# A gated delta-rule stage: where Pool's additions, the values' SiLU, the norm products and the convolution steps stand in the iteration

## The edit

Five things are moved; the arithmetic stays. Pool's decay additions for the next head, its squares and its bias now stand behind the end of the 16-row inverse. ScalarE activates both value features of the next head at the end of the iteration before, with the chunk-1 squares behind them. TensorE's query-norm products go from the tail to between the first and the second products of the 64-row level, the key-norm products to between the first and the second products of the 32-row level, and the last two projections from behind the two chunks of the first 32-row products to behind chunk 0 of the second 32-row (6) and of the first 64-row products (7). Three convolution steps (6 to 8) go between the 32- and 64-row results, and the rest move up in the tail. PSUM banks are dealt out anew (`WB`, `XB`, `DB`, `OB`, `SB`, `QB`), with waits to match.

```diff
--- before.py
+++ after.py
@@ -300,7 +300,8 @@
         N_X, N_T = 14, 8
         X_AT = [[4, 8], [10, 12], [13, 14]]
         T_AT = [[3, 6], [7, 8]]
-        WB, XB = [0, 4], [2, 6]
+        WB, XB = [6, 4], [0, 2]
+        DB, OB = [6, 4, 0, 2], [1, 3, 5, 7]
         CSTEPS = CONV_T * PAD
         N_INV = 2 * BLK
         KB = [0, 2]
@@ -309,7 +310,7 @@
         ZB = [6, 4, 0, 2]
         YB = [3, 5, 7, 1]
         FB = ZB + YB
-        SB, QB = 5, [1, 3]
+        SB, QB = 3, [5, 7]
 
         def heads(eng, body):
 
@@ -457,12 +458,13 @@
                 if not last:
                     pool.wait_ge(kw_done, i * VPK + VPK)
                     pool.wait_ge(pr_done, i * NG + NG)
+                    pool.wait_ge(inv_step, i * N_INV + N_INV)
                     decays(i + 1)
                     squares(i + 1)
                     biases(i + 1)
                 for g, (v, c) in enumerate(GC):
 
-                    pool.wait_ge(sqo_done, i * NG + g + 1)
+                    pool.wait_ge(sqo_done, (i + 1) * NG + g + 1)
                     if g:
                         pool.wait_ge(sq_added, i * NG + g)
                     pool.tensor_tensor(sqsum[:, :, c, :], sqsum[:, :, c, :], sqo[:, g, :, :], ALU.add
@@ -533,6 +535,7 @@
                 for v in range(VPK):
                     act.activation(eg[:, v, :, :], gb[:, v, 1, :, :], ACT.Exp).then_inc(eg_done, 1)
 
+            act.sem_inc(sqo_done, NG)
             copy_projected(0, range(2 * CONV_T))
             silu(0, 0)
             silu(0, 1)
@@ -541,11 +544,10 @@
             exponents(0, 1)
             query_norms(0)
             row_exponents(0)
+            silu(0, 2)
+            silu(0, 3)
 
             def body(i, last):
-                silu(i, 2)
-                silu(i, 3)
-
                 act.wait_ge(n_done, i * NG + NG)
                 for k in range(NBLK // 2, NBLK):
                     blocks_out(act, k)
@@ -585,30 +587,34 @@
                     copy_projected(i + 1, range(4, 6))
                 for c in range(CH):
                     negate(2 + c, w32[:, half_units(c), :], units(c, 2 * BLK))
-                    if not last:
-                        copy_projected(i + 1, [6 + c])
-                for c in range(CH):
-                    negate(4 + c, w64[P // 2:, half_units(c), :], units(c, P // 2)[P // 2:])
                 if not last:
+                    copy_projected(i + 1, [6])
+                negate(4, w64[P // 2:, half_units(0), :], units(0, P // 2)[P // 2:])
+                if not last:
+                    copy_projected(i + 1, [7])
                     silu(i + 1, 1)
+                negate(5, w64[P // 2:, half_units(1), :], units(1, P // 2)[P // 2:])
+                if not last:
                     log_norms(i + 1)
                     exponents(i + 1, 0)
+                    query_norms(i + 1)
                 for v in range(VPK):
                     act.wait_ge(s1_mm, i * VPK + v + 1)
-                    act.copy(s1[:, v, :, :].rearrange("p b n -> p (b n)"), ps[:, 2 * v, :]).then_inc(s1_done, 1)
+                    act.copy(s1[:, v, :, :].rearrange("p b n -> p (b n)"), ps[:, DB[v], :]).then_inc(s1_done, 1)
 
                 def square_outputs(chunk):
                     for g, (v, c) in enumerate(GC):
                         if c == chunk:
                             act.wait_ge(h_done, (i + 1) * NG + g + 1)
-                            act.activation(sqo[:, g, :, :].rearrange("p b n -> p (b n)"), ps[:, 2 * g + 1, :],
+                            act.activation(sqo[:, g, :, :].rearrange("p b n -> p (b n)"), ps[:, OB[g], :],
                                            ACT.Square).then_inc(sqo_done, 1)
 
                 square_outputs(0)
                 if not last:
                     exponents(i + 1, 1)
-                    query_norms(i + 1)
                     row_exponents(i + 1)
+                    silu(i + 1, 2)
+                    silu(i + 1, 3)
                 square_outputs(1)
 
             heads(act, body)
@@ -640,6 +646,7 @@
 
             def query_norms(n):
                 pe.wait_ge(sq_done, n * 2 + 2)
+                pe.wait_ge(proj_copied, n * 4 * CONV_T + 14)
                 for half in range(2):
                     pe.matmul(ps[:, QB[half], :], ones, raw[:, 1, 2 * half:2 * half + 2, PAD:], start=True, stop=True
                               ).then_inc(norm_mm, 1)
@@ -691,6 +698,7 @@
                 pe.wait_ge(silu_done, i * CONV_T + CONV_T)
                 pe.wait_ge(h_done, i * NG + NG)
                 for g, (v, c) in enumerate(GC):
+                    pe.wait_ge(sqo_done, i * NG + g + 1)
                     for b in range(B):
                         mm = pe.transpose(ps[:, VB[g], b * P:(b + 1) * P], act_t[:, 2 + v, feat_cols(b, c)], ident)
                     mm.then_inc(vt_mm, 1)
@@ -726,7 +734,7 @@
                     pe.wait_ge(w_in, (i + 1) * 16 + 16)
                     for j in range(4):
                         project_next(j)
-                    pe.wait_ge(proj_copied, (i + 1) * 4 * CONV_T + 2 * CONV_T)
+                    pe.wait_ge(proj_copied, (i + 1) * 4 * CONV_T + CONV_T)
                 else:
                     pe.wait_ge(z_done, i * 2 * VPK + 2 * VPK)
                 pe.wait_ge(t16_in, i * 8 * NBLK + 8 * NBLK)
@@ -738,6 +746,8 @@
                                        t16[:, u, :], start=True, stop=True)
                     mm.then_inc(w_mm, 1)
                 project_next(4)
+                if not last:
+                    pe.wait_ge(proj_copied, (i + 1) * 4 * CONV_T + 2 * CONV_T)
                 pe.wait_ge(ubd_in, i * 8 * NBLK + 8 * NBLK)
                 for c in range(CH):
                     pe.wait_ge(w_done, i * N_W + c + 1)
@@ -758,7 +768,9 @@
                                            n[a:a + 32, u // B, u % B, a + 32:a + 64], tt[a:a + 32, u, 0:32],
                                            start=True, stop=True)
                     mm.then_inc(w_mm, 1)
-                    project_next(6 + c)
+                if not last:
+                    pe.wait_ge(proj_copied, (i + 1) * 4 * CONV_T + 3 * CONV_T)
+                    key_norms(i + 1)
                 for c in range(CH):
                     pe.wait_ge(w_done, i * N_W + 2 + c + 1)
                     pe.wait_ge(x_done, i * N_X + X_AT[0][c])
@@ -769,9 +781,8 @@
                             mm = pe.matmul(ps[a:a + 32, XB[c], k * 32:(k + 1) * 32], w32[a + 32:a + 64, u, :],
                                            u128[a + 32:a + 64, u, a + 32:a + 64], start=True, stop=True)
                     mm.then_inc(x_mm, 1)
-                if not last:
-                    pe.wait_ge(proj_copied, (i + 1) * 4 * CONV_T + 3 * CONV_T)
-                    key_norms(i + 1)
+                    if c == 0:
+                        project_next(6)
                 for c in range(CH):
                     pe.wait_ge(tt_done, i * N_T + T_AT[1][c])
                     pe.sem_inc(w_seen, 1)
@@ -780,6 +791,10 @@
                         mm = pe.matmul(ps[64:, WB[c], k * 64:(k + 1) * 64], n[0:64, u // B, u % B, 64:],
                                        tt[0:64, u, :], start=True, stop=True)
                     mm.then_inc(w_mm, 1)
+                    if c == 0:
+                        project_next(7)
+                if not last:
+                    query_norms(i + 1)
                 for c in range(CH):
                     pe.wait_ge(w_done, i * N_W + 4 + c + 1)
                     pe.wait_ge(x_done, i * N_X + X_AT[1][c])
@@ -793,21 +808,22 @@
                 pe.wait_ge(x_done, i * N_X + X_AT[2][0])
                 for g in range(VPK):
                     for b in range(B):
-                        mm = pe.matmul(ps[:, 2 * g, b * P:(b + 1) * P], u128[:, g * B + b, :], vtok[:, g, b, :],
+                        mm = pe.matmul(ps[:, DB[g], b * P:(b + 1) * P], u128[:, g * B + b, :], vtok[:, g, b, :],
                                          start=True, stop=True)
                     mm.then_inc(dl_mm, 1)
                 if last:
                     pe.wait_ge(y_done, i * 4 + 4)
                 else:
                     pe.wait_ge(proj_copied, (i + 1) * 4 * CONV_T + 4 * CONV_T)
+                    pe.wait_ge(lnk_done, i + 2)
                 for g in range(VPK):
                     pe.wait_ge(dl_done, i * NG + g + 1)
...
                 if not last:
-                    pe.wait_ge(sqo_done, i * NG + VPK)
-                    query_norms(i + 1)
-                    pe.wait_ge(lnk_done, i + 2)
+                    pe.wait_ge(lnq_done, (i + 1) * 2 + 2)
                 for v in range(VPK):
                     g = VPK + v
...
             heads(pe, body)
             pe.wait_ge(wo_in, NKH * 16 + 16)
             pe.wait_ge(h_done, (NKH + 1) * NG)
-            pe.wait_ge(sqo_done, NKH * NG)
+            pe.wait_ge(sqo_done, (NKH + 1) * NG)
             output(NKH)
 
             pe.wait_ge(sq_added, NKH * NG)
@@ -991,23 +1005,24 @@
```

(26 more changed lines are left out.)

## What the kernel has to compute

```python
q, k, v, z = split(x @ W_qkvz);  b, a = split(x @ W_ba)
q, k, v = silu(causal_conv4(q, k, v))          # depthwise, 4 taps
beta = sigmoid(b);  g = -exp(A_log) * softplus(a + dt_bias)
q, k = l2norm(q), l2norm(k)                    # each key head serves two value heads
for t in range(256):
    state = state * exp(g[t])
    delta = beta[t] * (v[t] - k[t] @ state)
    state = state + outer(k[t], delta)
    o[t] = q[t] @ state
out = (rmsnorm(o) * (1 + norm_w) * silu(z)) @ W_out
x = layernorm(x + out)                         # five more sublayers follow
```

## Baseline

| what | value |
|---|---|
| profiled execution, its own time | 1873.99 us |
| its span | 1872.2 us |
| mean granted TensorE clock | 0.88 |
| TensorE busy | 1613.1 us (86%) |
| VectorE busy | 1154.6 us (62%) |
| ScalarE busy | 842.9 us (45%) |
| Pool busy | 393.9 us (21%) |
| copy and tap product of one projected half, mean | 588 and 694 ns |
| one iteration near the middle (707.11 to 778.79 us) | 71.68 us |

### Profiler output for the unedited kernel

The page is one execution under the profiler, slowest core; times in us unless marked ns, Lnnn a source line. Parts: engine busy times, 40 slices in busy tenths (PEclk is TensorE's granted clock), DMA queues, the critical chain, the costliest instruction groups (busy, mean ns, idle before and its releaser), DMA issues. The chain is left out here.

```text
span 1872.2 us, 32460 instructions
## 1 busy us (share of the span) xinstructions
PE 1613.1 (86%) x11226; PEld 1229.2 (66%) x11226; DVE 1154.6 (62%) x2648; ACT 842.9 (45%) x1882; POOL 393.9 (21%) x326
## 2 busy tenths in 40 slices
PE   6799999999999999999999998777578989888863
PEld 3576776776876876876776767746457757755542
DVE  4767877778778678778778677532233323366674
ACT  3554554554554554545645644121115534635531
POOL 3312322312313223223213212170010110021000
PEclk8789989889889889889889899788779999988886
DMA  2112102112112112112012021000300000020001
GB/s 89 46 18 62 45 16 62 39 22 62 39 22 62 39 22 62 39 22 62 24 37 58 9 56 23 1 34 12 145 1 1 0 0 0 0 82 1 1 1 70
DMA packets 125035, 65.03 MB, mean 35 GB/s; under 512 B 107168, under 2 KB 112416, under 8 KB 122176
## 3 DMA queue, kind: packets, MB, share of 16 engines
q1 hardware_dynamic: 89888, 61.33, 11.1%
q10 hardware_dynamic: 35104, 3.15, 1.4%
HBM read 56.98 MB, written 7.47 MB: 34 GB/s over the span
## 5 line engine op out<-in xcount | busy, mean ns | idle before, releaser
L903 DVE SCALAR_TENSOR_TENSOR d_act_t<-d_raw,d_taps,d_act_t 128x1024 f32<-128x1024 f32 x192 | 255.6, 1339 | 5.8 <-ACT d_act_t L496 2.4
L629 PE MATMUL d_ps<-x_feat,d_w 128*128 128x512 f32 x512 | 243.1, 614 | 1.0 <-DVE d_g_rows L877 1.0
L629 PEld LDWEIGHTS d_ps<-x_feat,d_w 128*128 128x128 f32 x512 | 93.7, 192 | 99.5 <-issue 95.0
L436 POOL TENSOR_TENSOR d_raw<-d_act_t 128x1024 f32<-128x1024 f32 x32 | 62.5, 1954 | 437.9 <-ACT d_act_t L501 437.9
L468 POOL TENSOR_TENSOR d_sqsum<-d_sqsum,d_sqo 128x512 f32<-128x512 f32 x64 | 89.6, 1401 | 268.8 <-ACT d_sqo L604 266.2
L493 ACT COPY d_raw<-d_ps 128x512 f32<-128x512 f32 x128 | 75.2, 588 | 132.6 <-PE d_ps L629 130.6
L673 PE MATMUL d_ps<-d_wo,d_dl 128*128 128x256 f32 x544 | 120.3, 379 | 1.6 <-ACT d_sqo L604 1.6
L561 ACT ACTIVATE d_sz<-d_ps 128x512 f32<-128x512 f32 x64 | 40.0, 625 | 178.5 <-PE d_ps L629 178.5
L629 PE MATMUL d_ps<-x_feat,d_wz 128*128 128x512 f32 x256 | 119.0, 598 | 0.0
L673 PEld LDWEIGHTS d_ps<-d_wo,d_dl 128*128 128x128 f32 x544 | 103.3, 190 | 22.6 <-issue 8.9
L430 POOL TENSOR_TENSOR d_e<-d_gb,d_future 128x512 f32<-128x512 f32 x64 | 82.4, 1318 | 163.1 <-DMA d_gb<-d_rows 149.4
(11 more groups left out here) (294 smaller groups left out, 3624.1 us busy)
## 6 DMA issues: line engine op xcount, KB each, us to landing
d_gb<-d_rows SPq DMA_DIRECT2D x16, 1024.0 KB, 5.3
d_w<-in_w SPq DMA_DIRECT2D x16, 512.0 KB, 3.4
d_wo<-in_wout SPq DMA_DIRECT2D x17, 256.0 KB, 2.8
d_wz<-in_wz SPq DMA_DIRECT2D x16, 256.0 KB, 2.8
d_blocks_u<-d_inv SPq DMA_DIRECT2D x16, 256.0 KB, 2.0
d_nblk<-d_blocks_n SPq DMA_DIRECT2D x16, 128.0 KB, 2.0
d_u<-d_blocks_u SPq DMA_DIRECT2D x128, 16.0 KB, 2.4
m_wqn<-in_m_wqn SPq DMA_DIRECT2D x1, 2048.0 KB, 9.6
```

The costliest lines, as they stand in the source:

```text
L629: last = pe.matmul(out, weights[:, k, f * P:(f + 1) * P], x.feat[:, k, half * 512:(half + 1) * 512], start=k == 0, stop=k == KT - 1)
L903: dve.scalar_tensor_tensor(acc, raw[:, f, :, k:k + S], taps[:, f * TAPS + k:f * TAPS + k + 1], acc, ALU.mult, ALU.add).then_inc(conv_step, 1)
```

## Expected

TensorE was taken to set the pace of a 71.7 us iteration. A gain of 5.5 us less 2.4 us lost nets 3.1 us in each of 15 iterations, 46 us: 1879 - 46 is 1833 us, range 1785 to 1870.

## Timing with the edit

The kernel now needs 3.8% more time.

The changed kernel takes 1946.99 us (median of four, 1939.82 to 1954.45) against 1874.66 us for the kernel before on the same chip: ratio 1.0385, 95% interval 1.0329 to 1.0441, slower. The profiled execution took 1954.45 us, span 1952.6 us, mean granted clock 0.861 (before 0.88). From the start of the first to the end of the last key-query products of the 16 iterations, divided by 15, an iteration takes 77.0 us, before 71.7 us (the last products themselves are 0.1 us of each): the 5.3 us more, 15 times, are the whole difference of the spans.

The account below looks back on a forecast made before the run.

Parts of the forecast that it names:

- The SiLU one iteration ahead: Before the value transposes: TensorE's wait for ScalarE goes, 2.6 us, and 16 transposes leave half clock, 1.4 us more.
- Pool's additions behind the inverse: In the 16-row inverse: moving the additions ends it 4 us sooner, and TensorE's 1.5 us wait before the 16-row products goes.
- the term for the levels: 32- and 64-row levels: outputs 3.1 us later, plus 1.7 for half-clock norm products; less 1.9 and 0.6 in the tail, 2.4 lost.
- The stand for the squares: Between the 64-row products: a 4.3 us chain with under 1 us of products to fill it, so TensorE stands some 3.4 us.
- the 2 us between the 32-row products: A TensorE stand of about 2 us that the moved projections leave there, helping part of the half clock remain.
- norm products at half clock: Query-norm products between the 64-row products: half clock makes the levels' outputs 1.7 us later.
- its harm to wide products: Part of the half clock around 756 to 766 us remains; wide products caught by it cost what is saved elsewhere.
- The tail: End of an iteration: gets back the norm products' 1.9 us and 0.6 us more.
- the early gains: Up to the first 16-row products: SiLU ahead, faster transposes and the sooner inverse together gain 5.5 us per iteration.
- The strongest way to the other side: From the 32-row level, clock low over both projections and norms: 5 to 6 us instead of 2.4, ending near 1885 us.

## Afterwards

### Why the prediction was wrong

It said 46 us faster, 1833 us; the change made the kernel 72 us slower, 1947 against 1875 us. The sign was missed. In what follows the levels are the 32- and 64-row steps by which TensorE joins the inverse, and the tail is all behind them in an iteration.

**The main cause.** In TensorE's list the query-norm products were put between the two products of the 64-row level, only 1.1 us of products behind the last projection whose copies, SiLU and squares they need. That chain takes 4.1 us behind the projection, and TensorE stands idle for 3.2 us of them in each iteration. The granted clock, which has come back to 2.4 GHz from a first stretch at 1.2 GHz, falls again within the stand, and the norm products (3.8 us instead of 1.9) and part of the 64-row products run at half speed. Time at half clock rises from 13.2 to 20.0 us per iteration. With the wait alone taken away (the products read squares that are ready) the kernel takes 1839.0 us, 108 us less, of which the wait's own length is 48. With the wait kept and a useless projection put ahead of it, it takes 1880.4 us, 67 us less, and is at half clock for 7.7 us per iteration. So the stand is paid a little more than twice: once as time, once and a quarter through the clock.

**It needs both moves.** With only the two projections and the key norms put back, the stand is still 2.7 us long and the kernel takes 1825.3 us; with only the norms put back 1850.6 us; with both 1825.1 us. With the projections and key norms put back, the iteration has one stretch at half clock (7.3 us), over the stand and the norm products (3.8 us instead of 1.9). It costs no more than the one that comes with both put back (10.2 us), which lies over the last 64-row products (3.6 us instead of 2.1) and the value products (3.8 us instead of 2.1). In the changed kernel a first stretch, begun at the 32-row level behind the 2.0 us for which TensorE stands for transposes, has already caught the key norms (3.6 us instead of 1.95) and a projection (3.8 us instead of 2.0), and the stand for the squares starts a second. That a first stretch makes the second dear is read from the traces; that the loss needs both moves is shown by the runs.

**Step by step.** The SiLU one iteration ahead was to save 2.6 us of waiting and 1.4 us of slow transposes: right, both are gone, the 16 transposes take 1.91 instead of 3.39 us. Pool's additions behind the inverse were to end it 4 us sooner and save 1.5 us: right, the inverse takes 8.0 us instead of 12.0 and the wait is gone. Together 5.5 us were forecast, 4.8 us came up to the first 16-row products.

The step that failed is the term for the levels. The stand for the squares was foreseen (3.4 us forecast, 3.2 measured), and so were the 2 us between the 32-row products (2.0). But the outputs of the levels were to come 3.1 us later by the new order and 1.7 us by norm products at half clock, 4.8 us together. Measured from the first 16-row products to the first value products, they come 12.7 us later (34.7 us in the mean, 31.9 to 36.6, instead of 22.0). Both parts are too small. The two stands and the norm products moved in are by the forecast's own numbers 3.4 + 2 + 1.9 = 7.3 us (measured 7.1), and it does not say what brings them down to 3.1. The rest, 5.6 us, goes with the clock. It was taken to be half for no longer than before, with its harm to wide products balanced by what is saved elsewhere; in the iteration shown, whose value products come 14.2 us later, the norm products lose 1.9 us by it, the key norms 1.6, and the two projections 1.8 and 1.1. The tail was to give back 1.9 + 0.6 = 2.5 us, and gave 2.7 (14.7 instead of 17.4). So levels and tail lost 10 us per iteration where 2.4 were forecast (the terms as given add to 2.3), and the 4.8 us of the early gains could not pay for it.

The strongest way to the other side, a low clock from the 32-row level over the projections and the norms, was the right mechanism. It was put at 5 to 6 us and about 1885 us, so even it ended within 1% of the kernel before; slower by over 1% had a chance of 0.04.

**The clock's price.** Between the changed kernel and the one with the stand filled by useless work, 12.3 us less at half clock made an iteration 5.0 us shorter: 0.4 us per us. Without the wait for the squares the same price gives 11.4 x 0.4 + 3.2 = 7.8 us, and 7.7 us were measured. The same price stands inside single kernels, where no edit differs: with the norms alone put back, iterations with 3.4 us at half clock take 68.0 to 68.3 us and those with 13.7 take 72.1 to 72.2; in the changed kernel those with 10.2 take 73.0 and 73.4, and those with 23.9 take 77.7 to 78.8. The Trainium skill, TensorE: Matmul & The Clock Gate, section Terms, puts the penalty at about the throttled time times (1 - K/N), half of it; the runs here show somewhat less. Part of that time is waiting, and the small products lose less than half: with the stand filled, one chunk of the second 32-row products took 1.06 us at half clock and the other 0.69 at full. That this makes up the difference was not worked out.

**What was left of the gains.** With both placements undone the kernel takes 1825.1 us, 51 us under the one before, 3.4 us per iteration and not 5.5. To the first 16-row products it gains 4.5 us (27.7 instead of 32.2 us), not 5.5; waits of 0.5 us for the SiLU and 0.3 us for the scaled queries are new there. Behind them it loses 1.1 us (40.6 instead of 39.5 us), about as much as a new wait of 1.0 us: three convolution steps (5.5 us) stand on VectorE ahead of the copy of the 64-row result that TensorE needs. That wait is read from the trace, no run took it away.

**Not settled.** Useless work in the first stand, between the 32-row products, made the changed kernel 28 us faster (1919.3 us), in the second stand 67 us. By the mean granted clock the first took away 53 us at half clock and the second 162; at 0.4 us per us that is an estimated 21 of the 28 and 65 of the 67 us. Why the clock gained so little from the first was not shown. Nor was it shown why, with the norms alone put back, the same list of work runs some iterations with 3.4 us at half clock and others with 13.7.

### What to carry to other kernels

Before independent work is moved into another engine's latency, follow its own inputs: work that waits for a chain begun just ahead of it fills no gap, it makes one. Price a stand of TensorE by the clock behind it as well; here each us at half clock cost 0.4 us, and a stand of 3.2 us cost 7.2. When two moves each make a stand, look at both in one timeline: alone they cost 0 and 25 us, together 122.

### What the runs showed of the hardware

Adding work made a kernel faster: a useless projected half per iteration, in the place of a stand, took the time from 1947 to 1880 us.

The clock also fell where TensorE did not stand. In the kernel before it was busy in every one of these windows, with 32-row products, key norms and then 64-row products, and the clock went to half at 756 us:

```profile
753.00:754.00 1.00, 1.00 (x35) 0.96 (x29) 0.94 (x3) 0.53 (x1) 0.00 (x0) 1.00 0.00 0
754.00:755.00 1.00, 1.00 (x12) 1.00 (x11) 0.94 (x3) 0.00 (x0) 0.00 (x0) 1.00 0.00 0
755.00:756.00 1.00, 1.00 (x16) 0.98 (x16) 0.65 (x2) 0.00 (x0) 0.00 (x0) 0.99 0.00 0
756.00:757.00 1.00, 1.00 (x13) 1.00 (x11) 0.00 (x0) 0.28 (x1) 0.00 (x0) 0.50 0.00 0
```

VectorE and Pool slowed each other wherever they met. In the kernel before, inverse steps of 0.2 us took 1.2 us beside Pool's additions, about the length of one addition (four in 4.94 us). In the changed kernel the additions stand beside VectorE's two query products, which take 2.36 us instead of 1.28, while the four additions take 5.69 us instead of 4.94; and three convolution steps beside Pool's squares took 5.46 us with both placements undone, and 3.93 us in the changed kernel, where they hardly met. The Trainium skill, GPSIMD Engine Reference, section Specifications, says that the SBUF interfaces are shared with VectorE, with contention where its instruction has two SBUF inputs; the inverse steps, the query products and the convolution steps all read two SBUF tensors, and the trace agrees.
